# Twelve embedding tables picked by one-hot products in two float32r parts, and the dense vector moved into free rows of the pair chunks

## What was changed

Tables 0 and 1, gathered before, are picked too: 12 picked tables and 14 gathered ones (56 gathers). A table is split into two float32r parts instead of three bf16 ones, the high part by a copy on ScalarE and the low one by a single subtraction on VectorE, and the one-hots are float32r, so a pick has 16 matmuls of 512 columns. The one-hots come from eight compares with a constant instead of two with a tensor of places, whose fill falls away. `pairs` has five chunks instead of four and is filled in two layers of copies instead of three; the dense vector and its rows of W1 are put by DMAs into rows that the pairs leave free, so that layer 1 has five matmuls for each slice as before. The turned vectors are copied with the table index innermost. The products of the first tile stand behind `turn(2, 0)` alone, and products, layers and turns are interleaved more finely after that.

```diff
-CHUNKS = 4
+CHUNKS = 5
+COPIES = [[(27, 5), (12, 8)], [(27, 0), (18, 13)], [(27, 22), (8, 6)], [(21, 18), (8, 1)]]
-PICK_TABLES = [6, 7, 18, 19, 20, 21, 22, 23, 24, 25]
+PICK_TABLES = [0, 1, 6, 7, 18, 19, 20, 21, 22, 23, 24, 25]
...
-        onehot = [sb(f"onehot{i}", [PICK_PARTS, PER_PART, BATCH], bf16) for i in range(2)]
+        onehot = [sb(f"onehot{i}", [PICK_PARTS, PER_PART, BATCH], fp32r) for i in range(2)]
+        high = [sb(f"high{i}", [PICK_PARTS, PER_PART, DIM], fp32r) for i in range(HIGH_BUFS)]
+        low = [sb(f"low{i}", [PICK_PARTS, PER_PART, DIM], fp32r) for i in range(2)]
...
+            for row, n, chunks, first in DENSE_AT:
+                of = a["dense_t"][first:first + n * chunks, :].rearrange("(c r) b -> r c b", r=n)
+                sp.dma_start(pairs[row:row + n, 0:chunks, :], of).then_inc(dense_rows_in, 16)
...
+            sp.wait_ge(w1_dense_ready, 1)
+            for row, n, chunks, first in DENSE_AT:
+                for c in range(chunks):
+                    sp.dma_start(w1[row:row + n, c, :], w1_dense[first + c * n:first + (c + 1) * n, :]
+                                 ).then_inc(w1_rows_in, 16)
...
-                    nc.tensor.matmul(out, hi[:, c, :], onehot[u % 2][:, c, :], start=c == 0, stop=False)
-                pe.wait_ge(left_ready, u + 1)
-                mid = upper(left[u % 2][:, :, :])
+                    nc.tensor.matmul(out, high[u % HIGH_BUFS][:, c, :], onehot[u % 2][:, c, :], start=c == 0, stop=False)
+                pe.wait_ge(low_ready, u + 1)
                 for c in range(PER_PART):
-                    nc.tensor.matmul(out, mid[:, c, :], onehot[u % 2][:, c, :], start=False, stop=False)
-                pe.wait_ge(table_lo_ready, u + 1)
-                for c in range(PER_PART):
-                    last = nc.tensor.matmul(out, table_lo[u % 2][:, c, :], onehot[u % 2][:, c, :],
+                    last = nc.tensor.matmul(out, low[u % 2][:, c, :], onehot[u % 2][:, c, :],
                                             start=False, stop=c == PER_PART - 1)
...
             turn(2, 0)
+            products(0, 0)
+            products(0, 1)
             turn(2, 1)
-            products(0)
-            products(1)
+            products(1, 0)
+            products(1, 1)
             turn(2, 2)
+            layer1(0, (0, 1))
             turn(2, 3)
-            layer1(0)
-            products(2)
+            layer1(0, (2, 3))
             layer2(0)
-            layer1(1)
+            products(2, 0)
+            layer1(1, (0, 1))
+            products(2, 1)
+            layer1(1, (2, 3))
...
-                nc.scalar.copy(vecs[:, t * TILE:(t + 1) * TILE, 1 + f0:1 + f0 + n].rearrange("d b n -> d n b"),
-                               turned[k % 2][:, 0:n * 128].rearrange("d (n b) -> d n b", n=n)
+                nc.scalar.copy(vecs[:, t * TILE:(t + 1) * TILE, 1 + f0:1 + f0 + n],
+                               turned[k % 2][:, 0:n * 128].rearrange("d (n b) -> d b n", n=n)
...
+            def make_high(u):
+                act.wait_ge(table_in[u % TABLE_BUFS], 32 * (u // TABLE_BUFS + 1))
+                if u >= HIGH_BUFS:
+                    act.wait_ge(picked_ready, u - HIGH_BUFS + 1)
+                nc.scalar.copy(high[u % HIGH_BUFS][:, :, :], table[u % TABLE_BUFS][:, :, :]).then_inc(high_ready, 1)
...
-                for half in range(2):
-                    c = slice(4 * half, 4 * half + 4)
-                    nc.vector.tensor_tensor(onehot[u % 2][:, c, :],
-                                            offset[u % 2][:, :].unsqueeze(1).to_broadcast([PICK_PARTS, 4, BATCH]),
-                                            place[:, c, :], ALU.is_equal).then_inc(onehot_ready, 1)
+                for c in range(PER_PART):
+                    last = nc.vector.tensor_scalar(onehot[u % 2][:, c, :], offset[u % 2][:, :], float(c), None, ALU.is_equal)
...
-                nc.vector.tensor_tensor(rest, words, upper(words), ALU.subtract).then_inc(left_ready, 1)
-                dve.wait_ge(left_ready, u + 1)
-                nc.vector.tensor_tensor(table_lo[u % 2][:, :, :], rest, upper(rest), ALU.subtract
-                                        ).then_inc(table_lo_ready, 1)
+            def make_low(u):
+                dve.wait_ge(high_ready, u + 1)
+                nc.vector.tensor_tensor(low[u % 2][:, :, :], table[u % TABLE_BUFS][:, :, :], high[u % HIGH_BUFS][:, :, :],
+                                        ALU.subtract).then_inc(low_ready, 1)
```

More of the change, by code:

```diff
@@ L18 @@
 PER_QUAD = HALF // QUADS
-CHUNKS = 4
[L22 to L25, removed]
-PICK_TABLES = [6, 7, 18, 19, 20, 21, 22, 23, 24, 25]
+CHUNKS = 5
+COPIES = [[(27, 5), (12, 8)],
+          [(27, 0), (18, 13)],
+          [(27, 22), (8, 6)],
+          [(21, 18), (8, 1)]]
+LAYERS = COPIES[:3] + [[(27, 22)] + COPIES[3]]
+DENSE_AT = [(27, 5, 5, 0), (32 + 27, 5, 5, 25), (96 + 21, 11, 5, 50), (64 + 27, 5, 4, 105)]
+DENSE_LAST = (64 + 27, 3, 4, 125)
+SPARE = (64 + 30, 2, 4)
+W1_ROW_LOADS = sum(chunks for _, _, chunks, _ in DENSE_AT) + 1
+PICK_TABLES = [0, 1, 6, 7, 18, 19, 20, 21, 22, 23, 24, 25]
 GATHER_TABLES = [f for f in range(TABLES) if f not in PICK_TABLES]
@@ L40 @@
 PICK_ID_BUFS = 4
+HIGH_BUFS = 3
 WARM_UPS = 12
-TURNS_AFTER = {1: [(0, 0)], 2: [(0, 1)], 3: [(0, 2)], 4: [(0, 3)], 5: [(1, 0)], 6: [(1, 1)], 7: [(1, 2)], 8: [(1, 3)]}
+TURNS_AFTER = {1: [(0, 0)], 2: [(0, 1)], 4: [(0, 2)], 5: [(0, 3)], 6: [(1, 0)], 7: [(1, 1)], 9: [(1, 2)], 10: [(1, 3)]}
 ACT_TURNS = NG * (TILES - 1)
+ACT_QUADS = (0, 2)
+DVE_QUADS = (1, 3)
 def build_dlrm(nc, a, y_out):
@@ L52, in build_dlrm @@
     bf16 = mybir.dt.bfloat16
+    fp32r = mybir.dt.float32r
     i32 = mybir.dt.int32
@@ L82, in build_dlrm @@
         identity = sb("identity", [128, 128])
-        h1 = [sb(f"h1_{i}", [128, S1, TILE]) for i in range(2)]
+        h1_both = sb("h1_both", [128, 2, HID1])
+        h1 = [h1_both[:, i, :].rearrange("p (s b) -> p s b", s=S1) for i in range(2)]
         h2 = sb("h2", [128, S2, BATCH])
+        w1_dense_both = h1_both[:, :, :]
+        w1_dense = h1_both[:, 0, :]
+        dense = h2[:, 0, :]
         y = sb("y", [1, BATCH])
@@ L109, in build_dlrm @@
         w1_dense_in = sem("w1_dense_in")
+        dense_rows_in = sem("dense_rows_in")
+        w1_rows_in = sem("w1_rows_in")
         w2_in = sem("w2_in")
@@ L121, in build_dlrm @@
         act_probe_zero = sem("act_probe_zero")
-        place_ready = sem("place_ready")
         offset_ready = sem("offset_ready")
         onehot_ready = sem("onehot_ready")
-        left_ready = sem("left_ready")
-        table_lo_ready = sem("table_lo_ready")
+        high_ready = sem("high_ready")
+        low_ready = sem("low_ready")
         picked_ready = sem("picked_ready")
@@ L145, in build_dlrm @@
         block = ctx.enter_context(nc.Block())
-        def upper(words):
-            return words.bitcast(bf16)[:, :, 1::2]
         def load_pick_ids(eng, u):
@@ L172, in _ @@
             load_table(sp, 1)
[L173 removed]
+            sp.dma_start(dense, a["dense_t"]).then_inc(dense_in, 16)
             for u in range(2, PICKED):
@@ L182, in _ @@
             sp.dma_start(w2[:, :, :], a["w2"]).then_inc(w2_in, 16)
+            for row, n, chunks, first in DENSE_AT:
+                of = a["dense_t"][first:first + n * chunks, :].rearrange("(c r) b -> r c b", r=n)
+                sp.dma_start(pairs[row:row + n, 0:chunks, :], of).then_inc(dense_rows_in, 16)
+            row, n, c, first = DENSE_LAST
+            sp.dma_start(pairs[row:row + n, c, :], a["dense_t"][first:first + n, :]).then_inc(dense_rows_in, 16)
+            row, n, c = SPARE
+            sp.dma_start(pairs[row:row + n, c, :], a["dense_t"][0:n, :]).then_inc(dense_rows_in, 16)
+            sp.wait_ge(w1_in, 16)
+            sp.wait_ge(w1_dense_ready, 1)
[3 more added lines that the diff above has]
+                                 ).then_inc(w1_rows_in, 16)
+            row, n, c, first = DENSE_LAST
+            sp.dma_start(w1[row:row + n, c, :], w1_dense[first:first + n, :]).then_inc(w1_rows_in, 16)
             sp.wait_ge(y_ready, len(Y_TILES))
@@ L214, in pick @@
                     pe.wait_ge(picked_placed, u - 1)
-                pe.wait_ge(table_in[u % TABLE_BUFS], 32 * (u // TABLE_BUFS + 1))
-                hi = upper(table[u % TABLE_BUFS][:, :, :])
+                pe.wait_ge(high_ready, u + 1)
                 for c in range(PER_PART):
@@ L266, in layer1, with products @@
-            def layer1(t):
+            def products(t, half):
+                if half == 0:
+                    pe.wait_ge(turned_act, min(NG * (t + 1), ACT_TURNS))
+                    if t == TILES - 1:
+                        pe.wait_ge(turned_dve, NG)
+                    if t == 0:
+                        pe.wait_ge(dense_placed, 1)
+                        pe.wait_ge(picked_placed, PICKED)
+                    if t >= 2:
+                        pe.wait_ge(pairs_act, t - 1)
+                        pe.wait_ge(pairs_dve, t - 1)
```

(134 more changed lines are left out.)

11 lines of the change are left out of this document (2 added, 9 removed).

## What the kernel has to compute

```python
e = stack([tbl_f[ids[:, f]] for f in range(26)], axis=1)      # 26 tables x 128 columns
v = concatenate([dense[:, None, :], e], axis=1)               # 27 vectors for each sample
z = concatenate([dense, einsum("bnd,bmd->bnm", v, v)[:, upper_triangle]], axis=1)
h = maximum(concatenate([z, dense], axis=1) @ W1 + b1, 0)     # 607 -> 512
h = maximum(h @ W2 + b2, 0)                                   # 512 -> 256
y = h @ W3                                                    # 256 -> 1
```

## Baseline

| what | value |
|---|---|
| times of three runs | 139.20, 141.64, 137.84 us |
| span of the profiled execution | 136.6 us |
| TensorE busy | 113.7 us (83%) |
| VectorE busy | 84.4 us (62%) |
| ScalarE busy | 58.3 us (43%) |
| GpSimd busy | 77.1 us (56%), of it 64 gathers 76.4 us |
| chain that ended last | GpSimd 39%, TensorE 33%, issue 17% of the span |
| one-hot compare, 125x2048 float16 on VectorE | 1222 ns, 2 for each table |
| subtraction for a part, 125x1024 float32 on VectorE | 1218 and 1225 ns, 2 for each table |
| memory traffic | 14.56 MB, 224 to 276 GB/s from 3 to 41 us |

### Profiler output for the unedited kernel

One profiled execution on the slowest core, in us unless ns is written; L12 is line 12 of the kernel. 1 busy time (PEld: TensorE's weight loads), 2 busy tenths in 40 slices (PEclk: granted clock), 3 DMA queues, 4 the chain that ended last, 5 costly groups with the idle time before them and its releaser, 6 DMA issues.

```text
span 136.6 us, 3637 instructions
## 1 busy us (share of the span) xinstructions
PE 113.7 (83%) x1576; PEld 75.2 (55%) x1576; DVE 84.4 (62%) x147; ACT 58.3 (43%) x131; POOL 77.1 (56%) x70
## 2 busy tenths in 40 slices
PE   6939999999999999999647468688499664997994
PEld 2213445545454454554336358687499553986981
DVE  6899999797977969780000695920069960792112
ACT  4044327174371633615441681993326500675220
POOL 3788898888888978888777877777600000000000
PEclk9995999999999999999995555999959999599999
DMA  3799999999999921112212211221100000000000
GB/s 96 259 276 263 247 239 236 235 229 224 223 231 323 343 78 38 38 38 58 55 41 62 65 55 50 58 61 52 50 24 0 0 0 5 5 5 0 0 0 1
DMA packets 6327, 14.56 MB, mean 107 GB/s; under 512 B 2245, under 2 KB 2245, under 8 KB 6184
## 3 DMA queue, kind: packets, MB, share of 16 engines
q1 hardware_dynamic: 3990, 9.88, 28.6%
q0 software_dynamic: 2048, 4.20, 12.1%
q10 hardware_dynamic: 274, 0.26, 0.8%
HBM read 14.33 MB, written 0.00 MB: 105 GB/s over the span
## 4 chain that ended last, share of the span: by engine, by line
POOL 39%; PE 33%; issue 17%; ACT 5%; DMA 3%; DVE 1%
POOL rows L199 39%; PE gram L262 11%; PE shared L285 9%; PE shared L296 6%; PE shared L280 3%; PE turned L241 3%; ACT pairs L355 3%; DMA rows<-in_tbl,ids 2%; ACT vecs L364 2%; DMA ids<-in_ids 1%; PE turned L311 1%; ACT h L406 1%; DVE vecs L477 1%; DVE h L500 0%; DVE y L506 0%
## 5 line engine op out<-in xcount | busy, mean ns | idle before, releaser
L199 POOL DMA_INDIRECT rows<-in_tbl,ids x64 | 76.4, 1194 | 20.7 <-issue 19.2
L355 DVE COPY pairs<-gram 27x128 f32<-27x128 f32 (+6 forms) x80 | 23.2, 290 | 22.7 <-PE gram L262 21.5
L355 ACT COPY pairs<-gram 27x128 f32<-27x128 f32 (+6 forms) x80 | 20.5, 256 | 18.3 <-PE gram L262 17.3
L460 DVE TENSOR_TENSOR onehot<-offset,place 125x2048 bf16<-125x2048 f16 x20 | 23.6, 1222 | 5.6 <-PE shared L227 5.4
L378 ACT COPY vecs<-shared 128x512 f32<-128x512 f32 x10 | 11.8, 1183 | 30.5 <-PE shared L227 30.5
L262 PE MATMUL gram<-vecs 128*27 128x27 f32 x1024 | 14.7, 210 | 10.0 <-issue 9.6
L220 PE MATMUL shared<-onehot,table 125*128 125x512 bf16 x80 | 19.8, 389 | 2.5 <-DVE onehot L460 2.5
L224 PE MATMUL shared<-onehot,left 125*128 125x512 bf16 x80 | 19.9, 394 | 0.0
L227 PE MATMUL shared<-onehot,table_lo 125*128 125x512 bf16 x80 | 18.9, 379 | 0.0
L285 PE MATMUL shared<-pairs,w 128*128 128x128 f32 x128 | 18.7, 294 | 0.0
L262 PEld LDWEIGHTS gram<-vecs 128*27 128x27 f32 x1024 | 12.7, 121 | 10.1 <-issue 9.3
(11 more groups left out here) (25 smaller groups left out, 62.3 us busy)
## 6 DMA issues: line engine op xcount, KB each, us to landing
table<-in_tbl SPq DMA_DIRECT2D x10, 448.0 KB
pick_ids<-in_pick_ids SPq DMA_DIRECT2D x9, 256.0 KB, 12.8
rows<-in_tbl,ids POOLq DMA_INDIRECT x64, 3.6
w<-in_w_pairs SPq DMA_DIRECT2D x1, 1024.0 KB, 14.0
table<-in_tbl SPq DMA_DIRECT2D x10, 52.0 KB
w_dense_both<-in_w_dense SPq DMA_DIRECT2D x1, 512.0 KB, 11.3
w<-in_w SPq DMA_DIRECT2D x1, 512.0 KB, 13.6
pick_ids<-in_pick_ids ACTq DMA_DIRECT2D x1, 256.0 KB, 5.4
```

What stands on the lines that cost most here:

```text
L199: pool.indirect_dma_start(rows[:, t, f, :], None, a[f"tbl_{GATHER_TABLES[f]}"], bass.IndirectOffsetOnAxis(ids[:, t, f:f + 1], 0)).then_inc ...
L355: last = copy(to[:, :, :, j, :], src[:, first:first + CHUNKS, :, :])
L460: nc.vector.tensor_tensor(onehot[u % 2][:, c, :], offset[u % 2][:, :].unsqueeze(1).to_broadcast([PICK_PARTS, 4, BATCH]), place[:, c, :], A ...
```

## Expected

The prediction took ScalarE to bound the picking stage; products starting 9 to 10 us earlier plus 2 us behind them made about 11.5 us off, 139.2 to 127.7 us, between 121 and 135 us.

## Timing with the edit

The edit saved 7.3% of the run time.

The kernel after took 131.00, 128.88, 127.35 and 129.69 us, median 129.28, against a median of 139.96 (137.84 to 141.64) for the kernel before; the ratio is 0.9267, with a 95% interval of 0.9107 to 0.9427. So it is faster by 7.3%, about 10 us. The medians and ranges in this document are of all executions of a kernel; the ratios, and the differences between kernels where nothing else is said, leave out the slow ones, over 1.5% above the fastest of the same kernel. The profiled execution is the one of 131.00 us, the longest of the four, with a span of 129.1 us against 136.6 before.

What follows compares the result with a forecast made beforehand.

Steps and rivals of the forecast that it cites:

- float32r at the bf16 rate: TensorE's picks: float32r matmuls, priced by no row, run as fast as bf16; a pick takes 3.4 us, 3.9 us with a turn.
- the strongest way to a slower kernel: Picking stage: float32r streams at half the bf16 rate, a pick takes about 7.3 us, the kernel about 163 us; slower had chance 0.15.
- a turned copy that was forecast at 1.25 us: ScalarE in the picking stage: in eight picks a turned copy of at most 1.25 us, within its 4.3 us.
- ScalarE then becomes the limit: Picking stage: ScalarE's own work sets the pace, 4.3 us for a pick with a turned copy, 3.1 us without, mean 4.2 us.
- the gathers keep 1.6 us each: Gathers beside the picks: the first 32 keep their pace and end near 56 to 58 us, before the picks near 60 us.
- 2 us for fewer pair copies and finer interleaving: Behind the products' start: pair copies fall from 20 to 16 per engine and tile, with fewer handovers; 2 us taken for it.
- the 20 small loads of W1 rows: Loads for layer 1: they should land before layer 1 needs them; no cost was given.
- the start of the products: End of the picking stage: both conditions of the products met at about 61 us, 9 to 10 us earlier than 70.8 us.

## Review

### Why the prediction was right, and where its steps were not

**The main cause.** The kernel after is faster because its picking stage ends earlier: a pick has 16 matmuls in place of 24, and a table in float32r streams at nearly the bf16 rate, so a pick went from 5.62 us to about 4.4 us, and the products began at 62.7 us in place of 70.8. The new picks put alone into the kernel before, with ten tables, took 130.0 us against 139.4. That is about 9 of the about 10 us that the whole change measured (129.3 us). In that run the shorter picks alone would not have been enough: its products, like those of the kernel before, waited for gathered rows last (3.59 and 3.08 us), and they began 8 us earlier because the 40th gather started at 59.1 us in place of 67.7. The new picks thus gave two things, shorter work for TensorE and faster gathers beside VectorE's new compares; no run has one without the other. In the kernel after only 32 gathers stand before the products, the rows are there in time, and the picks are the last.

**The price of float32r.** The forecast took float32r at the bf16 rate with no row to show it, and named half that rate as the strongest way to a slower kernel (163 us). The trace gives 0.23 to 0.24 us for 512 columns, against 0.215 us in bf16. The risk did not come true. With its turn a pick took TensorE 4.1 us (new picks alone, from 45.59 to 49.68 us), where the forecast had 3.9.

**What limits a pick.** The forecast made ScalarE the limit, at 4.3 us for a table with a turn and 4.2 us on average. The period came out near (4.38 us on average from the first pick to the twelfth, 9.28 to 57.45 us), the reason was another. ScalarE waited 15.1 us for tables, and its turned copy had fallen to 0.73 us, so its own work is 3.7 us; TensorE has 4.1 us of work for a pick with a turn, and VectorE 4.1 us for any (2.87 us of compares, 1.21 us for the low part). What lies above that goes with the loads of tables and ids, 500 KB and 256 KB for each of twelve, at some 230 GB/s with the gathers' bytes among them. With eight id loads left out, the waits fell to 3.1 us and the period of the last seven picks from 4.39 to 3.95 us, at which TensorE and VectorE were busy all the time. In the four runs with twelve new picks and all the id loads it was 3.96 to 4.49 us, the longer the more ScalarE waited for tables. So the number was right by luck, since a turned copy that was forecast at 1.25 us and a wait that was not forecast nearly balanced; the step that failed is "ScalarE then becomes the limit".

**Gathers and tables.** The forecast had the gathers keep 1.6 us each and end shortly before the picks. They became quicker, 1.14 us busy each in the picking stage in place of 1.39, with 0.30 us between two. With only ten picked tables the gathers still ended last; with twelve the rows were there, the products began 2.9 us earlier, and the kernel with the new picks and twelve tables but the old part behind them took 127.1 us (123.7 to 130.4). So the two tables are worth some 3 to 5 us more, where ten new picks have left the gathers the last to end.

**What lies behind the picks.** Here the forecast missed a cost. It gave 2 us for fewer pair copies and finer interleaving, and it said that the 20 small loads of W1 rows only had to land before layer 1 needs them. They landed in time, for layer 1 did not wait for them, but while SyncE issued them TensorE stood still again and again in the first tile's products, which took 13.7 us in place of 5.3. Left out, the kernel took 124.5 us, and with the same bytes in five loads 124.2 us: the 20 loads cost about 4 us. Without that the change would have been worth 13 to 15 us, more than the 11.5 us forecast. The whole change (129.3 us) is no faster than the new picks and tables with the old part behind (127.1 us), and the part behind, put alone on the old picks, took 136.4 us against 139.4. What the finer order and the fewer copies give by themselves stays open. From the first product to the end the old part took 65.8 us in the kernel before, 68.5 us with the new picks alone and 62.1 us with twelve tables; the new part, without issues among the products, took 60.8 us (loads left out) and 61.6 us (five loads). But in the run with 62.1 us TensorE's granted clock was 1.00 from 82 us to the end, in the two old ones 0.91 and 0.93 and in the two new ones 0.96, and the shortest execution of that kernel (123.74 us) is level with theirs (123.84 and 123.42 us).

**Sum.** 127.7 us was forecast, 129.3 us measured, within 121 to 135. In the profiled execution the start of the products came 1.7 us later than forecast (62.7, not 61), and of the 2 us for the part behind nothing was left. The mechanism of the gain, shorter picks with the gathers out of the way, was right; that the total came so near is partly luck, because a cost of 4 us was missed while the rest gained more than forecast. The missed cost was in a transfer, which the forecast judged by its deadline and not by what its issues do to another engine.

### What to carry to other kernels

When a stage is shortened on one engine, look at once at what ends next: here it was TensorE, then the gathers, then memory traffic, which is why ten picked tables would have left some 3 us, and why fewer loads of ids shortened a pick by 0.4 us at most. An engine off the chain can hold the gain back, as the gathers would have done at their old pace with ten picked tables. Put bulk loads of small rows into few DMAs, and issue them ahead of a stretch in which an engine runs hundreds of tiny instructions (the one run of this did both at once); the cost of 20 issues appeared on TensorE, as idle time without a releaser in steps of SyncE's issue. And time the parts of a change one by one: its best part was partly spent by its smallest.

### What the runs showed of the hardware

A stretch of products is sensitive to DMA issues of another engine: the first tile's 128 products of 27 columns took 4.8 to 5.6 us in the five kernels without issues among them, and 9.7 to 13.7 us in the three in which SyncE issued 20 loads at 0.7 us each. The granted clock does not explain it: at 0.50 a first tile took 4.8 us with no issues in it (new picks alone). That the two share something on the way of instructions or descriptors is a guess; which it is was not tried. The Trainium skill, page "Runtime: NRT & Kernel Launch", section "Instruction fetch mechanics", says that an engine fetches its instructions by a DMA queue of its own and that crossing from one block of them to the next is mostly hidden. If fetching is what the gaps in the products are, this case differs: in the kernel before they come to 9.6 us in all, in waits for which the profile shows no releaser. No run here shows that it is.

The length of GpSimd's gathers goes with what VectorE does at the time. In the kernel before, a gather beside a VectorE operation with two inputs from on-chip memory takes up to 1.98 us, one beside idle VectorE 0.94; in the kernel after, beside compares with one input, most take 1.09 us. VectorE's and GpSimd's timelines of the kernel before, then of the kernel after:

```profile
35.01 1.22 DVE L468 TENSOR_TENSOR left<-table 125x1024 f32<-125x1024 f32 x1
35.07 1.96 POOL L199 DMA_INDIRECT rows<-in_tbl,ids  x1 [0.30 <-issue]
```

```profile
18.30 1.21 DVE L487 TENSOR_TENSOR low<-table,high 125x1024 fp32r<-125x1024 f32 x1
18.43 1.89 POOL L223 DMA_INDIRECT rows<-in_tbl,ids  x1 [0.30 <-issue]
19.43 2.87 DVE L480 TENSOR_SCALAR onehot<-offset 125x512 fp32r<-125x512 f16 x8
20.63 1.09 POOL L223 DMA_INDIRECT rows<-in_tbl,ids  x1 [0.31 <-issue]
22.02 1.09 POOL L223 DMA_INDIRECT rows<-in_tbl,ids  x1 [0.30 <-issue]
```

The Trainium skill, page "SBUF — State Buffer", section "SBUF: two separate sides", states that VectorE and GpSimd share one pair of ports by an exclusive lock, which a VectorE operation takes in a two-port mode or, only against a GpSimd operation that reads that memory, with two inputs from it. The long gathers beside the two-input operations (1.89 and 1.96 us) agree with it if a gather counts as such a reader, which no run here tells.

In the picking stage the gathers took 0.25 us less each on average. The new picks replaced two-input compares with single-input ones and left out one of two subtractions; that this is what made the gathers faster is read from the overlaps above and was not tried by itself.

A float32r matmul of 512 columns lies 0.23 to 0.24 us from the next, and its weight load takes 0.19 to 0.20 us in place of 0.10 in bf16, shorter than the distance between two matmuls, so hidden behind the matmul before. A copy that writes the vectors with the table index innermost, reading from PSUM with a step, takes 729 ns on ScalarE for 128x512 elements in place of 1245 ns with the steps on the writing side.
